# Value matmuls of two neighbouring attention chunks issued together in every odd step

## The diff under test

In even steps point 1 has no value matmuls any more. In odd steps those of the chunk three steps back are issued there, and right behind them those of the chunk two steps back. Nothing else is changed.

```diff
--- before.py
+++ after.py
@@ -778,10 +778,11 @@
                 todo = [(n, nb, par if left else 1 - par) for n, nb, left in pieces(b, s)]
                 half = (len(todo) + 1) // 2
                 for point in range(2):
-                    if point == 1:
-                        lb, lpar, ls = lagging(b, par, s, LAG)
-                        if exists(lb):
-                            values(lb, lpar, ls)
+                    if point == 1 and s % 2 == 1:
+                        for lag in (LAG + 1, LAG):
+                            lb, lpar, ls = lagging(b, par, s, lag)
+                            if exists(lb):
+                                values(lb, lpar, ls)
                     now = todo[half:] if point else todo[:half]
                     if now:
                         piece(*now.pop(0), b, s)
```

## What the kernel has to compute

```python
h = table[ids]                                   # (8, 2048, 64)
n = layernorm(h)
c_q, c_kv = n @ Wq_comp, n @ Wkv_comp
q = concat([c_q @ Wqc, rope(c_q @ Wqr)])         # 64 wide, one head
k = concat([c_kv @ Wkc, rope(c_kv @ Wkr)])
v = c_kv @ Wv
wei = softmax(where(tril, q @ k.T / sqrt(64), -inf))
h = h + wei @ v
f = layernorm(h)
a = relu(f @ Wi.T + bi)                          # 128 wide
for l in range(2):                               # shared expert and the routed one of the token's sequence part
    a = relu(a @ Ws[l] + bs[l] + a @ Wr[l, e].T + br[l, e] + a)
out = h + a @ Wo.T + bo
```

## The kernel as it stood

| | before |
|---|---|
| median of three runs | 730.64 us (730.06 to 732.22) |
| profiled execution | 733.16 us, span 731.3 us |
| mean granted TensorE clock | 0.974 |
| TensorE matmul busy | 640.1 us (88%) |
| TensorE weight load busy | 404.0 us (55%) |
| VectorE busy | 359.3 us (49%) |
| ScalarE busy | 357.6 us (49%) |
| GpSimd busy | 335.2 us (46%) |

### Profiler output for the unedited kernel

One profiled execution on the slowest core, in us unless ns is written; L12 is line 12 of the kernel. 1 busy time (PEld: TensorE's weight loads), 2 busy tenths in 40 slices (PEclk: granted clock), 3 DMA queues, 4 the chain that ended last, 5 costly groups with the idle time before them and its releaser, 6 DMA issues.

```text
span 731.3 us, 11258 instructions
## 1 busy us (share of the span) xinstructions
PE 640.1 (88%) x3310; PEld 404.0 (55%) x3310; DVE 359.3 (49%) x656; ACT 357.6 (49%) x577; POOL 335.2 (46%) x398
## 2 busy tenths in 40 slices
PE   0035689899999999899999999899999999999937
PEld 0023446456666666556666656466666666655527
DVE  2123655566444745446446645356356644562140
ACT  4022234435664566434654476336664565445615
POOL 5368443356724573337534772347515753150120
PEclk9999799999999999989999999899999999999988
DMA  8424211310341034101431044102431253101121
GB/s 191 16 41 92 49 11 43 91 32 14 95 115 39 8 88 122 44 5 35 118 74 35 13 95 114 39 6 52 111 77 18 37 120 67 36 16 37 30 66 29
DMA packets 48064, 42.41 MB, mean 58 GB/s; under 512 B 25298, under 2 KB 36370, under 8 KB 48018
## 3 DMA queue, kind: packets, MB, share of 16 engines
q1 hardware_dynamic: 43410, 37.05, 17.9%
q0 software_dynamic: 4608, 4.73, 8.1%
HBM read 8.06 MB, written 4.19 MB: 17 GB/s over the span
## 4 chain that ended last, share of the span: by engine, by line
PE 59%; issue 20%; POOL 13%; DVE 3%; POOLq 2%; DMA 2%; ACT 1%; SPq 0%; DVEq 0%
PE Y L664 14%; PE S L645 7%; POOL G L507 7%; PE S L646 6%; PE M L726 6%; PE F L761 5%; PE S L726 3%; PE T L690 3%; PE F L741 2%; PE F L766 2%; PE T L697 2%; PE T L699 1%; PE F L749 1%; POOLq L497 1%; POOL xn L447 1%
## 5 line engine op out<-in xcount | busy, mean ns | idle before, releaser
L547 ACT ACTIVATE prob<-S 128x1024 f32<-128x1024 f32 (+2 forms) x160 | 143.3, 895 | 152.4 <-PE S L649 76.6
L918 DVE TENSOR_REDUCE pm<-M 128x1 f32<-128x512 f32 (+2 forms) x148 | 96.4, 651 | 146.3 <-PE M L726 81.2
L664 PE MATMUL Y<-prob,X 128*64 128x512 f32 (+3 forms) x640 | 160.5, 558 | 0.0
L507 POOL DMA_INDIRECT G<-in_table,rows_now x144 | 143.1, 993 | 34.6 <-issue 29.1
L645 PE MATMUL S<-Q,K 128*128 128x512 f32 (+1 forms) x320 | 138.3, 432 | 12.1 <-issue 6.4
L918 DVE TENSOR_REDUCE pm<-S 128x1 f32<-128x512 f32 (+3 forms) x172 | 95.8, 572 | 80.1 <-PE S L729 53.8
L646 PE MATMUL S<-Q,K 128*128 128x512 f32 (+1 forms) x320 | 119.3, 373 | 0.0
L456 POOL TENSOR_TENSOR stat<-stat,lnc 128x16 f32<-128x16 f32 (+1 forms) x57 | 58.8, 1031 | 131.8 <-DVE stat L902 57.1
L645 PEld LDWEIGHTS S<-Q,K 128*128 128x128 f32 x320 | 62.9, 197 | 33.3 <-issue 16.9
L726 PEld LDWEIGHTS M<-K,Q 128*128 128x128 f32 x148 | 28.8, 195 | 82.9 <-issue 50.0
L726 PE MATMUL M<-K,Q 128*128 128x512 f32 (+2 forms) x148 | 71.7, 484 | 1.1 <-DVE pm L918 1.1
(11 more groups left out here) (145 smaller groups left out, 919.5 us busy)
## 6 DMA issues: line engine op xcount, KB each, us to landing
Q<-QT SPq DMA_DIRECT2D x96, 128.0 KB, 2.7
wexp<-experts SPq DMA_DIRECT2D x60, 129.0 KB
K<-K SPq DMA_DIRECT2D x32, 128.0 KB, 2.2
H<-G SPq DMA_DIRECT2D x8, 512.0 KB, 3.8
out<-O SPq DMA_DIRECT2D x32, 128.0 KB, 2.0
G<-in_table,rows_now POOLq DMA_INDIRECT x144, 8.1
experts<-in_wr SPq DMA_DIRECT2D x1, 2048.0 KB
G<-experts SPq DMA_DIRECT2D x4, 129.0 KB
```

What stands on the lines that cost most here:

```text
L507: nc.gpsimd.indirect_dma_start(out=G[par][:, t, :], out_offset=None, in_=table_rows, in_offset=bass.IndirectOffsetOnAxis(ap=rows_now[:, t: ...
L547: nc.scalar.activation(prob[s % PBUF][:, first:end], S[s % 2][:, first:end], ACT.Exp).then_inc(p_ready, 1)
L664: ins = nc.tensor.matmul(Y[D * half:D * half + D, q0:q0 + w], X[par][:, part[0], :], prob[s % PBUF][:, col:col + w], start=first and not ( ...
L918: nc.vector.tensor_reduce(pm[c % 2][:, t % TPB, g:g + 1], max_bank(n, nb, s)[:, 0:w], AX.X, ALU.max).then_inc(m_free, 1)
```

## Forecast, written ahead of the run

TensorE was taken to bound the kernel. Per batch 8.5 us removed against 8.7 to 10.8 added, with the first batch gaining about 2, gave no change to 14 us lost: 733 us, between 722 and 743.

## On the chip

New time over old: 1.0198, so slower.

The changed kernel takes 745.57 us in the median (744.45 to 747.1), the kernel before 730.35 us (729.83 to 732.22) beside it. The ratio is 1.0198, with a 95% interval of 1.0167 to 1.0228: slower by about 15 us, and above the range that was forecast. The profiled execution's span is 743.1 us. Its mean granted TensorE clock is 0.972 over the whole span, beside 0.974 before, so the clock does not explain the loss; between 240 and 640 us it was even the higher one, 1.00 after and 0.98 before.

What follows compares the result with a forecast made beforehand.

Steps and rivals of the forecast that it cites:

- The sum behind it: Whole kernel: seven batches lose 0.2 to 2.3 us each, the first gains about 2; nearly no change to 14 us lost.
- What a value group costs alone: Even steps: removing a value group that stands alone frees 1.25 us, more than its own 1.08 us.
- as the second of a pair: Odd steps: the added second value group costs at most 1.08 us, perhaps 0.87 us.
- Waiting for F: Steps 10, 12, 14, 16, 18: ScalarE's turn-around of bank F leaves only about 0.3, 0.2, 0.8, 0.8, 0.4 us free.
- The other way that was thought possible: Five late steps: ScalarE frees F sooner, 0.9 us each, time about 719 us; chance of any faster result 0.36.
- the early steps: Even steps 0 to 8: steps 0, 2, 4 and 8 free all 1.25 us each, step 6 about 1.0 us.
- Step 6: Early step without MLP: about 1.0 us comes free, as a borrowed score bank waits for its reduction.
- The first batch: Start of the run, with no MLP beside it: gains about 2 us.
- The last batch: End of the run: counted among the seven batches that lose 0.2 to 2.3 us each.
- The lean: Whole kernel: within nearly no change to 14 us lost, the point forecast of 733 us leaned to the low end.

## Review

### Why the prediction was wrong

The main cause: without their value group, TensorE reached the next use of a PSUM bank before VectorE or ScalarE had emptied it, or before VectorE had the row maxima ready that come out of it. Without the gaps at the loop's restarts it waited 4.4 us a batch where it had waited 0.2, and the ten pairs, by difference, saved only some 2 us a batch against that: the median batch grew by 2.16 us. With exponential, relu and maxima cut to fewer columns in both kernels, the ten pairs cost 0.17 us in the median batch, and the total differed by 0.8 us (723.93 and 723.13) instead of 15.

The forecast was 733 us, from 722 to 743; it came to 745.57. The sum behind it allowed up to 14 us more than 730.64 us, so its own high end already lay above the range given. Point by point:

- **What a value group costs alone (1.25 us expected) and as the second of a pair (0.87 to 1.08 us expected): held, the first a little too high.** Removing the group shortened the steps that had no wait by 1.11 to 1.21 us. A pair of full groups took 1.86 us to the next matmul, and six of the odd steps without a wait grew by 0.85 to 0.88 us. The saving of 0.23 to 0.30 us a pair where nothing waits is real: with pairs in steps 1 and 5 alone those steps became shorter by 0.23 and 0.31 us, and the kernel ran at 0.9961 of the time before (0.9943 to 0.9979). The Trainium skill, TensorEngine Tiling (Array Packing), section Key Properties, says that changing the tiling mode drains TensorE; the trace agrees as far as it goes, since these matmuls, 64 columns wide among others of 128, run 1.86 us as two groups in a row and 1.01 us as each one alone. That such a drain is what a pair saves, no run here shows by itself.
- **Waiting for F, the single PSUM bank of the MLP, in the MLP steps: the sum was near, the waits named were only in part the right ones.** For steps 10, 12, 14, 16 and 18 about 2.5 us was expected to come free, and 2.0 did. Only in steps 14 and 18 did bank F end the wait (0.26 and 0.70 us). In steps 10 and 16 it was bank T, the single bank of the projections and transposes: in step 10 TensorE was held 0.69 us by ScalarE's copy of the projection's input, which stands in its queue behind a 0.92 us exponential. In step 12 it was held 0.60 us for row maxima on VectorE and not by ScalarE's relu. The other way that was thought possible, 0.9 us free in each of these five steps, did not come: they gave 0.08 to 0.73.
- **The step that failed: the early steps were taken as nearly free.** Steps 0 to 8 were to give 6.0 us a batch and gave 4.8. Step 6 was most of the error: 1.0 us expected, 0.15 found. The forecast let the reduction that frees the S bank cost 0.25 us of the 1.25, but in VectorE's queue a 1.21 us layer-norm sum stood ahead of it, and TensorE waited 0.84 us. Bank M, in which VectorE reduces the other score pieces, was not considered at all. With the even step shorter, the next piece comes 0.70 us too early for it in step 3 and 0.27 us in step 9; these waits fall into odd steps, which were counted as paying only for the second value group. All in all 6.85 us was removed a batch and 9.01 added, where 8.5 and 8.7 to 10.8 were expected.
- **The two ends failed too.** The first batch was to gain about 2 us, as no MLP stands beside it, and it lost 0.7 us (69.48 for 68.75), although the granted clock was 1.00 between 110 and 130 us, beside 0.93 before. Between 85 and 160 us TensorE waited four times at bank T, 3.1 us in all, which it had not done before, and 1.4 us at bank M instead of 0.2. The last batch was counted like the others, with at most 2.3 us lost; with what follows it, it lost 5.5. Its step 9 alone grew by 2.92 us: 0.56 us more wait for bank M, a second value group, and a granted clock of 0.50 under the pair, which took 3.48 us instead of 1.94.
- **The lean, and luck.** The loss of a middle batch, 2.16 us, lay within the 0.2 to 2.3 us that the sum allowed, but in part by luck: the second groups ran near the low end of their price, and waits that stood in no term took the place of the high end. The point forecast leaned to the low end, which leaves no room for such waits.

Pairing only in the later half of the steps cost everything (746.36 us), pairing only in the earlier half nothing (727.8 us). So the loss belongs to those emptied steps where TensorE must wait for a bank, above all the five beside the MLP, and not to the pair.

What stays open: which share of the loss belongs to which bank, since the shortened reductions, exponentials and relus were put in together, and 2.4 us of waits a batch remained with them; why the first and last batches still lost more than 2 us each with the pairs then; and how much of the 15 us an execution gains or loses at the loop's restarts.

### What to carry to other kernels

On an engine that looks saturated, each piece of work may also be the cover under which other engines empty a bank. Before moving it, take each single buffer that is used on both sides of it, and add up on the other engine's queue when that buffer comes free: not only the operation that frees it, but all that stands ahead of it in program order. Grouping like matmuls is worth its saving only at those places where the gap left behind has no such wait; two pairs chosen so gained 0.4%, ten pairs lost 2%.

### What the runs showed of the hardware

The gap at the loop's restart ("issue", TensorE waiting for nothing that the profile shows) is not constant: twice between 240 and 640 us, with a sum of 6.4 us before, 4.0 after, and 5.3 and 5.9 us in the kernels with five early and two pairs. The granted clock behind it is not the same either: in the trace before it was 0.50 behind both gaps, and steps 0 and 1 took some 3 us longer there; in the trace after it was 0.50 behind the first (315.5 to 318.5 us) and 1.00 behind the second (476 to 482 us). These differences are as large as those that one looks for in a single trace, which is why the step table takes medians of the middle batches.
